# Block 0's ids spread over partitions by TensorE instead of broadcast by DMA, and the second table's comparison moved ahead

## The chip, the cores and the metric

The kernel runs on one NeuronCore of one Trainium2 chip. The metric is the device time of the whole program in microseconds (us). Three runs of the kernel before gave 365.13, 365.53 and 366.86 us, so its median is 365.53 us. Times inside the program come from one profiled execution, counted from the start of its span.

## The reference

It is a recommendation tower. For each of 2048 samples it looks up 26 rows of 128 floats in 26 tables, adds one dense row, takes the dot products of all pairs of these 27 rows, and sends the 351 products with the dense row through three layers:

```python
e = jnp.stack([tbl_0[ids[:, 0]], ..., tbl_25[ids[:, 25]]], axis=1)      # (2048, 26, 128)
combined = jnp.concatenate([e, r_dense_x[:, None, :]], axis=1)
interact = jnp.einsum('bfd,bgd->bfg', combined, combined)
z = interact[:, TRIU_I, TRIU_J]                                         # 351 pairs
h = jnp.concatenate([z, r_dense_x], axis=1)
h = jnp.maximum(h @ W_top1 + b_top1, 0.0)                               # 479 -> 512
h = jnp.maximum(h @ W_top2 + b_top2, 0.0)                               # 512 -> 256
y = h @ W_top3                                                          # 256 -> 1
```

The ids are int32, everything else is float32.

## The kernel before

The 2048 samples are worked through in 8 blocks of C = 256. The 10 smallest tables (8 chunks of 125 rows each, the tenth 10 chunks) live in SBUF. A row of one of them is picked by a matmul with a one-hot matrix: VectorE compares the 256 ids of the block, which must stand alike in all partitions, with the row number of each partition and chunk (`compare`, L743), and TensorE multiplies the table by the result (`pick_rows`, L398 and L399; the table is split into two rounded parts `tab_hi` and `tab_lo`). The ids stand in `idb`, five slots of 128 x 256 int32, and each is filled by a DMA that reads 1 KB from memory once for each partition (`load_idb`, L240). The row numbers stand in a PSUM tile `numbers`. One-hot matrices have three sets of eight slots (`onehot`), used in turn by the tables.

The rows of the other 16 tables are fetched by indirect DMAs that GpSimd (POOL) issues, 32 for a block (`gather`, L358), and TensorE transposes them four at a time (`transpose_rows`, L410).

Block 0 is special, because the tables arrive during it. SyncE (SP) issues the loads of the table units (8 chunks, 500 KB, in two DMAs of 112 and 13 partitions, `load_unit`, L254) into five staging slots. ScalarE (ACT) copies each unit to `tab_hi` (L570) and, rounded, into two PSUM banks named `gram` (L580). VectorE subtracts these from the unit, which gives `tab_lo` (L792). TensorE may pick from table j when unit j is in both parts and its one-hot matrix is there. In block 0 VectorE's program is, by the loop at its end: comparison 0, rests (`table_lo`) 0, rests 1, comparison 1, rests 2, comparison 2, and so on; table 9 has a comparison in two parts and its own last rests of 2 chunks. Each engine executes its instructions in the order in which they are written; nothing is rescheduled. Before table 1 on TensorE stands a group of four transposes (`TURNS`), which waits for the first four gathers. A staging slot is free when unit i - 5 is in both parts.

After the ten tables TensorE computes the pair products of the block (L430), and ACT and VectorE split the MLP's weights, which came through the staging slots as well. In the blocks that follow TensorE also works on the MLP of the block before.

## Time and profile before

| | |
|---|---|
| median of 3 runs | 365.53 us |
| profiled execution, its own time | 365.15 us |
| its span | 363.1 us |
| TensorE (PE) busy | 328.8 us, 91% |
| VectorE (DVE) busy | 236.7 us, 65% |
| GpSimd (POOL) busy | 244.6 us, 67% |
| ScalarE (ACT) busy | 141.6 us, 39% |
| mean granted TensorE clock | 0.981 |

A busy time is that of the whole span, and a mean over stages with different limits. So each stage is to be read by itself: which engine is without a gap there, and which wait ends last. In the lines of the timeline the first column is the start in us, the second the duration, and what stands in brackets at the end is how long the engine had been idle and what ended that.

### The profile page before, as it was taken

Reading aid. Unit: us, or ns where it says so; the run is one execution under the profiler, and the core shown is the slowest. Engines: PE = TensorE matmul, PEld = TensorE weight load, DVE = VectorE, ACT = ScalarE, POOL = GpSimd, SP = SyncE. Lnnn points to the kernel's source line nnn. Section 1 sums busy time; section 2 is a strip of 40 time slices with the busy share of each in tenths; the row PEclk is TensorE's granted clock in tenths of the full one; section 3 lists DMA queues with packets and bytes.
Section 4 is the critical chain, followed back from the end, with each engine's and each line's share of the span. In section 5 each row is a group of like instructions: output and inputs, shape, how many; then the busy total and the mean of one; then the engine's idle time right before and its main releaser. Section 6 shows DMA issues by size and latency. Waiting matters only on the chain.

```text
span 363.1 us, 14398 instructions
## 1 busy us (share of the span) xinstructions
PE 328.8 (91%) x6258; PEld 310.8 (86%) x6258; DVE 236.7 (65%) x217; ACT 141.6 (39%) x307; POOL 244.6 (67%) x264
## 2 busy tenths in 40 slices
PE   0786757999999999999999999999999999998777
PEld 0786646999999998999899998999999999997765
DVE  4899774895469664985489564976389545940131
ACT  3779451343334333343343333343334233333212
POOL 6777777777777777777777777777777777750000
PEclk9999995999999999999999999999999999999989
DMA  6999744753446533684357533763265434811410
GB/s 178 261 260 263 223 102 115 166 153 81 99 111 158 113 79 95 160 131 95 90 142 140 105 83 105 170 125 83 79 146 138 112 87 111 156 44 32 59 40 0
DMA packets 53929, 44.42 MB, mean 122 GB/s; under 512 B 33235, under 2 KB 48080, under 8 KB 53906
## 3 DMA queue, kind: packets, MB, share of 16 engines
q1 hardware_dynamic: 44100, 26.98, 33.5%
q0 software_dynamic: 8192, 16.79, 18.3%
q10 hardware_dynamic: 1614, 0.31, 0.5%
q8 instruction: 18, 0.29, 0.3%
q14 instruction: 5, 0.04, 0.0%
HBM read 38.08 MB, written 5.98 MB: 121 GB/s over the span
## 4 chain that ended last, share of the span: by engine, by line
PE 84%; DVE 8%; issue 4%; DMA 2%; ACT 1%; SPq 1%; ACTq 0%
PE ring_m L398 20%; PE ring_m L399 19%; PE gram L430 14%; PE ring_t L410 8%; PE ring_m L437 5%; DVE onehot L743 5%; PE ring_m L439 4%; PE ring_m L438 4%; DVE tab_lo L792 3%; PE mlp L437 3%; PE mlp L438 2%; PE mlp L439 2%; DMA stage<-in_tbl 2%; SPq L254 0%; PE ring_t L437 0%
## 5 line engine op out<-in xcount | busy, mean ns | idle before, releaser
L358 POOL DMA_INDIRECT rows<-in_tbl,ids_all x256 | 243.7, 952 | 79.1 <-issue 76.2
L743 DVE TENSOR_TENSOR onehot<-idb,numbers 125x2048 fp32r<-125x2048 int32 (+1 forms) x88 | 184.8, 2135 | 30.6 <-PE ring_m L399 28.0
L398 PE MATMUL ring_m<-onehot,tab_hi 125*128 125x256 f32 x656 | 167.8, 294 | 17.2 <-DVE tab_lo L792 12.2
L399 PE MATMUL ring_m<-onehot,tab_lo 125*128 125x256 f32 x656 | 162.7, 286 | 0.0
L398 PEld LDWEIGHTS ring_m<-onehot,tab_hi 125*128 125x128 f32 x656 | 127.8, 195 | 18.8 <-issue 18.6
L399 PEld LDWEIGHTS ring_m<-onehot,tab_lo 125*128 125x128 f32 x656 | 128.1, 195 | 0.1
L564 ACT COPY et<-ring_t 128x512 f32<-128x512 f32 x64 | 42.0, 659 | 63.3 <-PE ring_t L410 61.5
L430 PE MATMUL gram<-et 128*27 128x27 f32 x4096 | 55.5, 197 | 9.8 <-issue 9.6
L430 PEld LDWEIGHTS gram<-et 128*27 128x27 f32 x4096 | 46.6, 110 | 20.6 <-issue 11.6
L558 ACT COPY et<-ring_m 128x256 f32<-128x256 f32 x80 | 27.8, 408 | 50.9 <-PE ring_m L399 50.9
L770 DVE SCALAR_TENSOR_TENSOR h_lo<-ring_m,h_hi 128x256 fp32r<-128x256 f32 x30 | 12.6, 423 | 50.4 <-ACT h_hi L624 50.4
L410 PE MATMUL ring_t<-ident,rows 128*128 128x128 f32 x256 | 40.4, 280 | 1.4 <-DMA rows<-in_tbl,ids_all 0.7
L410 PEld LDWEIGHTS ring_t<-ident,rows 128*128 128x128 f32 x256 | 29.0, 141 | 3.9 <-issue 2.1
L437 PE MATMUL ring_m<-z_lo,w_hi 117*128 117x256 f32 (+1 forms) x90 | 28.5, 317 | 0.0
L439 PE MATMUL ring_m<-z_hi,w_hi 117*128 117x256 f32 (+1 forms) x90 | 25.6, 284 | 0.7 <-issue 0.7
L438 PE MATMUL ring_m<-z_hi,w_lo 117*128 117x256 f32 (+1 forms) x90 | 25.7, 285 | 0.0
L624 ACT ACTIVATE h_hi<-ring_m 128x256 fp32r<-128x256 f32 x30 | 11.6, 386 | 36.0 <-PE ring_m L439 36.0
L601 ACT COPY zc<-gram 128x432 f32<-128x432 f32 x32 | 16.6, 520 | 21.8 <-PE gram L430 20.4
L776 DVE TENSOR_SCALAR h<-h,w3s 128x256 f32<-128x256 f32 x7 | 3.1, 449 | 30.0 <-ACT h L630 30.0
L437 PEld LDWEIGHTS ring_m<-z_lo,w_hi 117*128 117x128 f32 (+1 forms) x90 | 17.3, 193 | 1.4 <-issue 0.8
L438 PEld LDWEIGHTS ring_m<-z_hi,w_lo 117*128 117x128 f32 (+1 forms) x90 | 17.5, 194 | 0.0
L439 PEld LDWEIGHTS ring_m<-z_hi,w_hi 117*128 117x128 f32 (+1 forms) x90 | 17.4, 193 | 0.0
(71 smaller groups left out, 249.9 us busy)
## 6 DMA issues: line engine op xcount, KB each, us to landing
idb<-in_col_ids SPq DMA_DIRECT2D x80, 128.0 KB
scratch<-zc SPq DMA_DIRECT2D x28, 182.2 KB
stage<-in_tbl SPq DMA_DIRECT2D x10, 448.0 KB
rows<-in_tbl,ids_all POOLq DMA_INDIRECT x256
z<-scratch SPq DMA_DIRECT2D x16, 117.0 KB
dense_x<-in_r_dense_x SPq DMA_DIRECT2D x8, 128.0 KB
stage<-in_W_top SPq DMA_DIRECT2D x3, 256.0 KB
z<-scratch SPq DMA_DIRECT2D x7, 104.0 KB
```

The costliest lines, as they stand in the source:

```text
L358: pool.indirect_dma_start(out=rows[:, t, k, :], out_offset=None, in_=tables[f], in_offset=bass.IndirectOffsetOnAxis(ap=ids_all[:, b, t, k: ...
L398: nc.tensor.matmul(out, tab_hi[0:ROWS, FIRST[j] + k, :], chosen[:, k - c, :], start=(k == 0), stop=False)
L399: last = nc.tensor.matmul(out, tab_lo[0:ROWS, FIRST[j] + k, :], chosen[:, k - c, :], start=False, stop=(k == CHUNKS[j] - 1))
L410: last = nc.tensor.transpose(ring_t[(t * TU + u) % 2][:, (f % 4) * P:(f % 4 + 1) * P], rows[:, t, f, :], ident[:, :])
L430: last = nc.tensor.matmul(gram[u][32 * q:32 * q + F, k * F:(k + 1) * F], one, one[:, 0:F], start=True, stop=True)
L437: nc.tensor.matmul(out, w_hi, x_lo, start=start, stop=False)
L438: nc.tensor.matmul(out, w_lo, x_hi, start=False, stop=False)
L439: return nc.tensor.matmul(out, w_hi, x_hi, start=False, stop=stop)
L558: last = nc.scalar.copy(out, src[:, :, :, t, :, :])
L564: nc.scalar.copy(feature(t, NT + 4 * u, nf), ring_t[(t * TU + u) % 2][:, 0:nf * P].rearrange("d (f s e) -> d f s e", f=nf, e=2)).then_inc( ...
L601: nc.scalar.copy(products_out(t, u), products_in(t, u)).then_inc(products_copied, 1)
L743: nc.vector.tensor_tensor(unit_slots(i).rearrange("p n (s r) -> p n s r", r=WIDE), ids, row, ALU.is_equal).then_inc(onehot_ready, 1)
```

## The change

In block 0 the ten broadcasts into `idb` go. One DMA loads the 10 x 256 ids of the resident tables into `ids_first` (ten partitions), ACT turns them into float32 (`ids_float`), and TensorE spreads the ids of table j over all 128 partitions by one float32 matmul per table (`spread_ids`): the stationary operand is column j of the identity, repeated 128 times, so each output row is row j of `ids_float`. The output goes to half a PSUM bank, `mlp` for even j and `spare` for odd j. Comparison j of block 0 reads the ids from there, and the row numbers from a copy in SBUF, `numbers_first`. In the other blocks the ids come from `idb` and the row numbers from `numbers`, as before; `numbers` is now a part of the bank `spare`.

Matmuls 0 and 1 stand at the start of TensorE's program, and matmul j + 2 at the head of `pick_rows(0, j)`, where it waits until comparison j has been made. SP issues the loads of the units without broadcasts and waits for `onehot_ready` between them. VectorE makes comparison 1 before the rests of table 0, and comparison i + 1 after the rests of table i.

```diff
@@ buffers
+        ids_first = sb("ids_first", [NT, C], i32)
+        ids_float = sb("ids_float", [NT, C])
+        numbers_first = sb("numbers_first", [P, sum(sorted(set(CHUNKS))), WIDE])
...
-        numbers = ps("numbers", [P, sum(rowid), WIDE])
+        spare = ps("spare", [P, 512])
+        numbers = spare[:, 0:sum(rowid) * WIDE].rearrange("p (n r) -> p n r", r=WIDE)
...
+        def ids_over_partitions(b, j):
+            if early(b, 1):
+                return spare[:, C:2 * C] if j % 2 else mlp[:, 0:C]
+            return idb[:, j % IDB, :]
@@ sync
             sp.dma_start(ids_all[:, 0, :, :], row_ids[:, 0]).then_inc(ids0_loaded, 16)
-            load_idb(0, 0)
-            load_unit(0)
-            for j in range(1, IDB):
-                load_idb(0, j)
-                load_unit(j)
+            sp.dma_start(ids_first[:, :], col_ids[:, 0:C]).then_inc(ids_first_loaded, 16)
+            for i in range(STAGES):
+                load_unit(i)
             load_dense(0)
             sp.dma_start(ids_all[:, 1:NB, :, :], row_ids[:, 1:NB]).then_inc(ids_loaded, 16)
-            for i in range(IDB, NU):
+            for i in range(STAGES, NU):
                 load_unit(i)
-                if i < NT:
-                    sp.wait_ge(onehot_ready, UNITS_UPTO[i - IDB])
-                    load_idb(0, i)
@@ tensor
+            def spread_ids(j):
+                if j >= 2:
+                    pe.wait_ge(onehot_ready, UNITS_UPTO[j - 2])
+                nc.tensor.matmul(ids_over_partitions(0, j), ident[0:NT, j:j + 1].broadcast_to([NT, P]), ids_float[:, :],
+                                 start=True, stop=True).then_inc(ids_spread, 1)
             def pick_rows(b, j):
+                if early(b, 1) and j + 2 < NT:
+                    spread_ids(j + 2)
...
+            pe.wait_ge(numbers_ready, 2 * len(rowid))
...
+            pe.wait_ge(ids_float_ready, 1)
+            for j in range(2):
+                spread_ids(j)
             pick_rows(0, 0)
@@ scalar
+            act.wait_ge(ids_first_loaded, 16)
+            nc.scalar.copy(ids_float[:, :], ids_first[:, :]).then_inc(ids_float_ready, 1)
             for i in range(NU):
                 table_hi(i)
@@ vector
-                if c == 0:
-                    dve.wait_ge(idb_loaded[j % IDB], (b * (NT // IDB) + j // IDB + 1) * 16)
+                if c == 0 and early(b, 1):
+                    dve.wait_ge(ids_spread, j + 1)
+                elif c == 0:
+                    dve.wait_ge(idb_loaded[j % IDB], ((b - 1) * (NT // IDB) + j // IDB + 1) * 16)
...
-            for i in range(NU):
-                if i == 0:
-                    compare_table(0, 0)
+            compare_table(0, 0)
+            compare_table(0, 1)
+            table_lo(0)
+            for i in range(1, NU):
                 table_lo(i)
-                if 1 <= i < NT:
-                    compare_table(0, i)
+                if i + 1 < NT:
+                    compare_table(0, i + 1)
```

VectorE at the start of block 0 stood before so (L743 is a comparison, L792 the rests of a unit, two instructions each):

```order
L743 TENSOR_TENSOR onehot<-idb,numbers 125x2048
L792 TENSOR_TENSOR tab_lo<-stage,gram 125x512 x4
L743 TENSOR_TENSOR onehot<-idb,numbers 125x2048
L792 TENSOR_TENSOR tab_lo<-stage,gram 125x512 x2
L743 TENSOR_TENSOR onehot<-idb,numbers 125x2048
```

and stands now so (L766 is the comparison, L815 the rests):

```order
L766 TENSOR_TENSOR onehot<-mlp,numbers_first 125x2048
L766 TENSOR_TENSOR onehot<-spare,numbers_first 125x2048
L815 TENSOR_TENSOR tab_lo<-stage,gram 125x512 x4
L766 TENSOR_TENSOR onehot<-mlp,numbers_first 125x2048
L815 TENSOR_TENSOR tab_lo<-stage,gram 125x512 x2
L766 TENSOR_TENSOR onehot<-spare,numbers_first 125x2048
```

Comparison 1 went in front of the rests of tables 0 and 1, and each later comparison in front of the rests of its own table.

TensorE between table 0 and table 1 stood before so (L398 and L399 pick, L410 are the transposes of gathered rows):

```order
L398 MATMUL ring_m<-onehot,tab_hi 128x256
L399 MATMUL ring_m<-onehot,tab_lo 128x256
L410 MATMUL ring_t<-ident,rows 128x128 x4
L398 MATMUL ring_m<-onehot,tab_hi 128x256
L399 MATMUL ring_m<-onehot,tab_lo 128x256
```

and stands now so (L390 is the spreading matmul, here that of table 3):

```order
L413 MATMUL ring_m<-onehot,tab_hi 128x256
L414 MATMUL ring_m<-onehot,tab_lo 128x256
L425 MATMUL ring_t<-ident,rows 128x128 x4
L390 MATMUL spare<-ids_float,ident 128x256
L413 MATMUL ring_m<-onehot,tab_hi 128x256
L414 MATMUL ring_m<-onehot,tab_lo 128x256
```

The spreading matmul of table 3 stands behind the transposes of the first four gathered groups.

## Rows read from the trace of the kernel before

**Rows 1.** The page: busy time, share of the span and instructions.

```profile
PE 328.8 (91%) x6258; PEld 310.8 (86%) x6258; DVE 236.7 (65%) x217; ACT 141.6 (39%) x307; POOL 244.6 (67%) x264
```

**Rows 2.** Stretches: length, busy time of each engine, clock, DMA share, GB/s.

```profile
5.00:10.00 5.00, 0.00 (x0) 0.00 (x0) 3.27 (x3) 2.37 (x4) 3.78 (x5) 1.00 0.98 275
...
15.00:20.00 5.00, 5.00 (x29) 5.00 (x30) 5.00 (x6) 3.25 (x5) 3.78 (x5) 1.00 1.06 260
...
35.00:40.00 5.00, 3.96 (x31) 3.78 (x32) 5.00 (x7) 3.39 (x8) 3.78 (x5) 1.00 1.00 288
```

**Rows 3.** Timeline of VectorE (DVE), block 0: start, duration, what.

```profile
4.92 2.29 DVE L743 TENSOR_TENSOR onehot<-idb,numbers 125x2048 fp32r<-125x2048 int32 x1 [2.52 <-DMA idb<-in_col_ids]
8.94 1.28 DVE L792 TENSOR_TENSOR tab_lo<-stage,gram 125x512 fp32r<-125x512 f32 x2 [1.73 <-ACT gram L580]
11.25 1.28 DVE L792 TENSOR_TENSOR tab_lo<-stage,gram 125x512 fp32r<-125x512 f32 x2 [1.02 <-ACT gram L580]
12.45 2.28 DVE L743 TENSOR_TENSOR onehot<-idb,numbers 125x2048 fp32r<-125x2048 int32 x1
14.65 1.28 DVE L792 TENSOR_TENSOR tab_lo<-stage,gram 125x512 fp32r<-125x512 f32 x2
...
18.04 1.28 DVE L792 TENSOR_TENSOR tab_lo<-stage,gram 125x512 fp32r<-125x512 f32 x2
...
42.40 0.41 DVE L792 TENSOR_TENSOR tab_lo<-stage,gram 125x256 fp32r<-125x256 f32 x1
```

**Rows 4.** Chain of waits that ended last, end of block 0's tables: start, duration, what.

```profile
39.68 2.80 DVE onehot L743 x2
...
42.91 0.36 PE ring_m L398
```

**Rows 5.** Timeline of all engines, start of the program (SPq is SP's queue).

```profile
0.75 0.41 SPq L257 DMA_DIRECT2D ids_all<-in_row_ids  x1
...
2.86 1.10 POOL L358 DMA_INDIRECT rows<-in_tbl,ids_all  x1 [1.38 <-DMA ids_all<-in_row_ids]
...
6.75 0.94 POOL L358 DMA_INDIRECT rows<-in_tbl,ids_all  x1 [0.30 <-issue]
...
9.68 1.04 ACT L570 CAST tab_hi<-stage 125x1024 fp32r<-125x1024 f32 x1 [0.25 <-DMA stage<-in_tbl]
...
12.61 1.04 ACT L570 CAST tab_hi<-stage 125x1024 fp32r<-125x1024 f32 x1 [0.87 <-DMA stage<-in_tbl]
```

**Rows 6.** Timeline of TensorE (PE), tables 0 and 1 of block 0.

```profile
10.48 0.55 PE L398 MATMUL ring_m<-onehot,tab_hi 125*128 125x256 f32 x1 [10.48 <-DVE tab_lo L792]
...
13.82 0.41 PE L399 MATMUL ring_m<-onehot,tab_lo 125*128 125x256 f32 x1
14.94 1.11 PE L410 MATMUL ring_t<-ident,rows 128*128 128x128 f32 x4 [0.71 <-DMA rows<-in_tbl,ids_all]
15.70 0.56 PE L398 MATMUL ring_m<-onehot,tab_hi 125*128 125x256 f32 x1
...
18.90 0.28 PE L399 MATMUL ring_m<-onehot,tab_lo 125*128 125x256 f32 x1
19.02 0.28 PE L398 MATMUL ring_m<-onehot,tab_hi 125*128 125x256 f32 x1
```

**Rows 7.** Timeline, end of the program: two float32 matmuls of 256 columns.

```profile
360.21 1.02 PE L498 MATMUL mlp<-h,w3s 128*1 128x256 f32 x4 [0.66 <-ACT h L630]
```

**Rows 8.** Stretch of these two matmuls (columns of rows 2).

```profile
359.60:361.30 1.70, 1.02 (x4) 0.28 (x4) 0.00 (x0) 0.86 (x3) 0.00 (x0) 1.00 0.00 0
```

**Rows 9.** Timeline of ACT: copy of 256 elements per partition.

```profile
40.51 0.42 ACT L617 CAST dense_hi<-dense_x 128x256 fp32r<-128x256 f32 x1
```

**Rows 10.** Stretches around the change of the granted clock (columns of rows 2).

```profile
52.80:63.05 10.25, 7.74 (x333) 6.94 (x332) 5.36 (x3) 2.24 (x4) 7.81 (x9) 0.50 0.46 109
63.05:349.70 286.65, 278.96 (x5473) 265.29 (x5472) 186.01 (x160) 103.48 (x238) 197.84 (x209) 1.00 0.49 110
```

**Rows 11.** Timeline of DVE: the first comparisons of block 1.

```profile
51.54 6.62 DVE L743 TENSOR_TENSOR onehot<-idb,numbers 125x2048 fp32r<-125x2048 int32 x3
```

More of the change, by code:

```diff
@@ L740, in compare @@
                 shape = [ROWS, n, C // WIDE, WIDE]
-                ids = idb[0:ROWS, j % IDB, :].rearrange("p (o s r) -> p o s r", o=1, r=WIDE).broadcast_to(shape)
-                row = numbers[0:ROWS, first:first + n, :].unsqueeze(2).broadcast_to(shape)
+                ids = ids_over_partitions(b, j)[0:ROWS].rearrange("p (o s r) -> p o s r", o=1, r=WIDE).broadcast_to(shape)
+                row = (numbers_first if early(b, 1) else numbers)[0:ROWS, first:first + n, :].unsqueeze(2).broadcast_to(shape)
                 nc.vector.tensor_tensor(unit_slots(i).rearrange("p n (s r) -> p n s r", r=WIDE), ids, row,
@@ L815, in _ @@
                 first = sum(m for m in rowid if m < n)
-                nc.vector.tensor_copy(numbers[:, first:first + n, :],
-                                      rowid[n][:, :].unsqueeze(2).broadcast_to([P, n, WIDE])).then_inc(numbers_ready, 1)
-            dve.wait_ge(numbers_ready, len(rowid))
-            for i in range(NU):
-                if i == 0:
-                    compare_table(0, 0)
+                for place in (numbers_first, numbers):
+                    nc.vector.tensor_copy(place[:, first:first + n, :],
+                                          rowid[n][:, :].unsqueeze(2).broadcast_to([P, n, WIDE])).then_inc(numbers_ready, 1)
+            dve.wait_ge(numbers_ready, 2 * len(rowid))
+            compare_table(0, 0)
+            compare_table(0, 1)
+            table_lo(0)
+            for i in range(1, NU):
                 table_lo(i)
-                if 1 <= i < NT:
-                    compare_table(0, i)
+                if i + 1 < NT:
+                    compare_table(0, i + 1)
             dense_rest(0)
```

1 line of the change is left out of this document (added).

## The prediction

> **What bounds the kernel now.** I began with the page's busy shares. TensorE is busy for 91% of the span, GpSimd for 67%, VectorE for 65% [rows 1]. The mean hides that the kernel has two regimes, so I read the stretches next. From 63 us on TensorE is busy for 278.96 of 286.65 us [rows 10], and no edit touches what it does there. In block 0's tables VectorE has no gap: 5.00 of 5.00 us from 15 to 20 us and again from 35 to 40 us [rows 2]. The chain of waits says the same: it goes through VectorE up to 42.8 us and only then to TensorE, which starts table 9 at 42.91 us [rows 4]. So the time at which VectorE ends block 0's tables is passed on to all that follows, us for us, and the change is worth what it moves that end.
>
> In VectorE's timeline [rows 3] the steps are regular: from one instruction group to the next the two rests of a unit take 1.20 us (11.25 to 12.45) and a comparison 2.20 us (12.45 to 14.65). It idles 2.52 us before comparison 0, 1.73 us before rests 0 and 1.02 us before rests 1, and then never again until its last rests at 42.40 us.
>
> The DMA engines are the second thing that is full: share 0.98 at 275 GB/s from 5 to 10 us and 1.06 at 260 GB/s from 15 to 20 us [rows 2].
>
> **The change, part by part.**
>
> *The order on VectorE.* Before, rests 3 to 10 and comparisons 3 to 9 are what is left from 18.04 us on [rows 3]. After the change the same set is left when comparison 3 starts. So the gain is 18.04 us less the start of comparison 3, less any stall behind it. What stands before comparison 3 is now: comparison 0, 1, rests 0, 1, comparison 2, rests 2.
>
> *Start of comparison 0.* The ids of ten tables come in one DMA of 10 KB, issued second. The first DMA, issued at 0.75 us, was there at 2.86 us [rows 5], 2.1 us later. The second, issued some 0.45 us later, should land at 3.1 to 3.3 us. ACT's copy of 256 elements takes 0.42 us [rows 9]: 3.6 us. The spreading matmul is in full float32. Two such matmuls of 256 columns took 1.02 us at the end of the program [rows 7], about 0.5 us each, at a granted clock of 1.00, that is 2.4 GHz [rows 8]. In the first 18 us TensorE runs at its lower level, 1.2 GHz, though the clock's column reads 1.00 from 15 to 20 us as well [rows 2]: from the first pick of table 0 to its 16th it is 3.34 us, some 0.21 us a step after a longer first one, while later one of 256 columns follows the other by 0.12 us (18.90 to 19.02) [rows 6]. So a spreading matmul costs 0.85 us of TensorE's time there, and some 1.05 us until its result can be read. Comparison 0 starts near 4.65 us, against 4.92 us now [rows 3]. The two added copies of row numbers on VectorE lie in the idle 2.52 us and cost nothing; without that cover they would cost a few tenths.
>
> *Up to comparison 3, if only VectorE and ACT decide.* 4.65 + 2 x 2.20 = 9.05 us for rests 0 (8.94 now, so moving comparison 1 forward fills the old idle 1.73 us and costs 0.1). Rests 0 end at 10.3 us. Rests 1 no longer wait for the transfer: unit 1 was ready at 9.68 us and unit 2 at 12.61 us [rows 5], 2.9 us for 500 KB of table and 128 KB of ids, and without the broadcasts each unit comes a fifth earlier. ACT's rounded copy of unit 1 needs only the first half of rests 0, so rests 1 start at about 10.4 us, not at 11.25. Then 10.4 + 1.20 + 2.20 + 1.20 = 15.0 us for comparison 3. The gain would be 18.04 - 15.0 = 3.0 us: 2.2 for the comparison that fills idle time and 0.8 for the wait before rests 1.
>
> *The wait that is added.* Comparison 3 now waits for the spreading matmul of table 3. On TensorE this stands behind table 0 and behind the first four transposes. Those wait for four gathers: now TensorE idles for them and starts at 14.94 us [rows 6]. The fourth gather was issued from 6.75 to 7.69 us [rows 5], so it takes 7.2 us from there. Does the change hasten it? The five units that SP issues at once are 2.5 MB. At 260 GB/s [rows 2] less the 50 GB/s that gathers of 64 KB (128 rows of 512 bytes) need at one in about 1.25 us, they keep the engines busy for 12 us, until about 15 us. So gathers meet the same full DMA engines as now, and I take the same 14.94 us. Bounds: the queue's relief by 640 KB of ids in five units (2.5 us at 260 GB/s) could bring them as early as 12.4 us, in which case TensorE's table 0, whose last pick starts at 13.82 us [rows 6], decides; from the other side large table packets alone ahead of them could cost about as much as a unit's 2.4 us, 17.3 us. I take the row's value since nothing in that stretch gets emptier.
>
> The transposes hold TensorE from 14.94 to 15.70 us [rows 6]. The spreading matmul then ends at 15.70 + 1.05 = 16.75 us, and comparison 3 starts at 16.8 us, 1.8 us late. Behind it table 1 is picked at the low clock: 3.4 us from 16.55 us, to 20.0 us. The spreading matmul of table 4 gives its result at 20.6 (if the clock has risen meanwhile) to 21.0 us. VectorE wants it at 16.8 + 2.20 + 1.20 = 20.2 us: another stall of 0.4 to 0.8 us, or none if the clock rises early. I take 0.6. From table 5 on TensorE has a margin: it needs 1.9 us for a table at the high clock, 0.6 for transposes, 0.5 for spreading, 3.0 in all, against VectorE's 3.4 us a table.
>
> What is queued behind the stalled comparison is all of VectorE's block 0, so both stalls count fully: 3.0 - 1.8 - 0.6 = 0.6 us gained.
>
> *The rest.* The comparison's own time: it read ids from SBUF and numbers from PSUM and now the reverse. Both had one operand of each kind. No row shows 2048 elements read from PSUM. The rests read a full operand there, two times 512 elements in 1.20 us [rows 3]; at that rate, start-up of four instructions included, a comparison would take 2.40 us, which is the dear end, 2 us over ten comparisons. At the cheap end I allow 0.1 us less for each, 1 us. I take 2.20 us a step, since these rests are so short that their start-up explains their rate. Ten spreading matmuls add about 3 to 6 us to TensorE, all while it waits for VectorE anyway, except the two above. SP's waits for `onehot_ready` go; the staging slots now set the loads, and no load is late, since VectorE uses a unit every 3.4 us and the DMA brings one in 2.4. The ids of block 1 are wanted at 51.54 us [rows 11] and are issued as before. The weights' units are freed by rests 6 to 8, which with the stalls come up to 1.8 us later than now; they are copied after all picks, so this has several us to hide in.
>
> **A rule of the skill against it.** The four gathers share the DMA engines with SP's loads, and the trace shows that they take 7.2 us from the end of issue while the share is about 1 [rows 2, 5]. The Trainium skill ("DMA: Bandwidth & Descriptors", section Queues, rings and completion order) says that an engine takes its queues in turn and empties a whole packet of descriptors from one before it goes to the next. By that rule the gathers would have to sit out table packets only, of 4 KB pieces, where some of their turns were behind 1 KB pieces of ids; they would come later, as in the second rival below. The trace of before can't tell it, because both kinds of pieces stood ahead of them.
>
> **The sum.** The profiled execution took 365.15 us (span 363.1 and 2.05 around it). Less 0.6 us: 364.55 us. It is 0.38 us under the median of the runs, 365.53 us, and its three runs lie 1.7 us apart. I put the same distance back: 364.9 us, a change of -0.2%. What a measurement can tell from no change is about 0.5%, 1.8 us.
>
> **Rivals.**
>
> *The full gain.* The gathers land before 13.6 us, or the spreading matmul is ready in time in some other way. Then the stall is under 0.6 us, table 4's falls away as well, and the gain is 2 to 3 us: 362.5 to 363.5 us. For it: the broadcasts go, 128 KB of each 628 KB. Against it: table 0's picks keep TensorE until 14.0 us whatever the gathers do, so even then the matmul is ready at 15.8 us and not at 15.0.
>
> *Slower: the gathers are pushed back.* The place is the four transposes before table 1. Each us by which they start later than 14.94 costs VectorE 1 us. The gain is 15.5 us less that start: nothing is left at 15.5 us, and at 17.3 us the kernel is slower by 1.8 us, 367.3 us. For it: TensorE already waits at this point [rows 6], and only large pieces are left ahead of the gathers. Against it: POOL issues them at the same times and total bytes are fewer.
>
> *TensorE's clock takes or gives some.* It was granted at half from 52.80 to 63.05 us after a stretch with gaps, and the first picks of block 1 ran low [rows 10]. At 0.21 instead of 0.12 us a pick, the ten picks before 63 us lost 0.9 us. With the stretch elsewhere, 1 us either way: 363.9 to 365.9 us.
>
> *The change does nothing for the end*, because something other than VectorE ends block 0: 365.5 us. Against it stands the chain [rows 4]; I give it little.
>
> **How the numbers follow.** Forecast case with its clock noise, -0.5 to +1.7 us of gain: 0.50. Full gain, over 1.8 us: 0.32. Pushed back gathers or dearer comparisons, slower by over 1.8 us: 0.12; slower by less than that: 0.06, which counts as the same, as do the 0.05 that I give, within the 0.50, to the case that something other than VectorE ends block 0. So faster by over 0.5%: 0.32, the same 0.56, slower 0.12. The likeliest case alone reaches from 363.8 to 366.0 us. The range for 8 in 10 takes in the full gain, 365.5 - 3.0 = 362.5 us, and gathers that start 1.5 us late, 366.6 us.
>
> **What would show it.** In the changed profile: comparison 0 near 4.65 us; comparison 1 directly behind it and rests 0 at 9.0; rests 1 at 10.4; the transposes of TensorE near 14.9 us; comparison 3 at 16.8 us with an idle time of 1.8 us put down to the spreading matmul; a smaller one before comparison 4; none later; table 9's first pick at 42.3 us instead of 42.91. It would be wrong if comparison 3 started near 15 us (full gain) or after 17.5 us (slower), if a comparison's step were not 2.20 us, or if the first pick of table 9 and the end of the span moved by different amounts, beyond the clock's 1 us.

## The result, and the profile after

The changed kernel is slower: 375.35 us (median of 4 runs, 374.3 to 376.91) against 365.33 us for the kernel before, run beside it (4 runs, 364.53 to 366.86). The ratio is 1.027, with a 95% interval of 1.024 to 1.030. The prediction of 364.9 us missed by 10.5 us, and the time lies 8.8 us above the upper end of its range, 366.6 us. The profiled execution took 374.3 us, with a span of 372.4 us against 363.1 us. All ratios here, and those of the experiments, are formed without the runs that lie more than 1.5% above the fastest run of the same kernel, while a time called a median is that of all its runs.

The page of the changed kernel, to be read against [rows 1]. The first row is busy time, share and instructions; the second is one of the page's DMA queues, with packets, MB and share; the third is TensorE's pair products, with idle time before them at the end.

```profile
PE 338.1 (91%) x6278; PEld 315.9 (85%) x6278; DVE 237.0 (64%) x219; ACT 143.6 (39%) x308; POOL 244.6 (66%) x264
...
q8 instruction: 19, 0.31, 0.3%
...
L445 PE MATMUL gram<-et 128*27 128x27 f32 x4096 | 55.9, 197 | 16.0 <-issue 15.6
```

Only 20 matmuls and 20 weight loads were added. But the products now have 16.0 us of idle time before them, 15.6 of which the profile puts down to issue. The same two rows of the kernel before:

```profile
q8 instruction: 18, 0.29, 0.3%
...
L430 PE MATMUL gram<-et 128*27 128x27 f32 x4096 | 55.5, 197 | 9.8 <-issue 9.6
```

So about 6 of the 9.3 us are idle time before and inside products, and one more packet of instructions came in. The queue's row says what a packet is: 0.31 MB in 19 packets, 16 KB each. I call one of these a page of instructions.

Block 0's tables did nearly what was predicted. VectorE's timeline of the changed kernel (start, duration, what), against [rows 3]:

```profile
4.55 2.29 DVE L766 TENSOR_TENSOR onehot<-mlp,numbers_first 125x2048 fp32r<-125x2048 f32 x1 [1.97 <-PE mlp L390]
6.75 2.28 DVE L766 TENSOR_TENSOR onehot<-spare,numbers_first 125x2048 fp32r<-125x2048 f32 x1
8.95 2.62 DVE L815 TENSOR_TENSOR tab_lo<-stage,gram 125x512 fp32r<-125x512 f32 x4
11.49 2.28 DVE L766 TENSOR_TENSOR onehot<-mlp,numbers_first 125x2048 fp32r<-125x2048 f32 x1
13.69 1.27 DVE L815 TENSOR_TENSOR tab_lo<-stage,gram 125x512 fp32r<-125x512 f32 x2
16.88 2.29 DVE L766 TENSOR_TENSOR onehot<-spare,numbers_first 125x2048 fp32r<-125x2048 f32 x1 [1.92 <-PE spare L390]
```

The loss is behind them. TensorE's timeline of the products of block 0 and the first transposes of block 1, in the kernel before:

```profile
46.32 2.07 PE L430 MATMUL gram<-et 128*27 128x27 f32 x128 [0.79 <-issue]
48.32 0.66 PE L410 MATMUL ring_t<-ident,rows 128*128 128x128 f32 x4
48.91 0.37 PE L430 MATMUL gram<-et 128*27 128x27 f32 x21
52.01 0.56 PE L430 MATMUL gram<-et 128*27 128x27 f32 x43 [2.73 <-issue]
...
55.58 2.07 PE L430 MATMUL gram<-et 128*27 128x27 f32 x127 [0.98 <-issue]
59.19 1.86 PE L430 MATMUL gram<-et 128*27 128x27 f32 x113 [1.54 <-issue]
64.19 0.65 PE L410 MATMUL ring_t<-ident,rows 128*128 128x128 f32 x4
```

and in the changed kernel:

```profile
47.60 1.74 PE L445 MATMUL gram<-et 128*27 128x27 f32 x128 [0.79 <-issue]
49.27 0.66 PE L425 MATMUL ring_t<-ident,rows 128*128 128x128 f32 x4
49.86 0.21 PE L445 MATMUL gram<-et 128*27 128x27 f32 x1
53.97 0.87 PE L445 MATMUL gram<-et 128*27 128x27 f32 x63 [3.90 <-issue]
...
58.11 1.90 PE L445 MATMUL gram<-et 128*27 128x27 f32 x128 [1.25 <-issue]
62.50 2.13 PE L445 MATMUL gram<-et 128*27 128x27 f32 x127 [2.48 <-issue]
66.60 0.30 PE L445 MATMUL gram<-et 128*27 128x27 f32 x5 [1.98 <-issue]
70.42 0.99 PE L425 MATMUL ring_t<-ident,rows 128*128 128x128 f32 x4
```

Read the counts. Before, TensorE stops after 149 products (128 + 21), and then each time about 128 steps further on: 43 products, four transposes and 80 products, then 127 products. The last 113 run to the end. After, it stops after 129, and the fourth stop comes 5 products before the end. A product, like a transpose, is a weight load and a matmul, so 128 of them are 256 instructions, and 40 added instructions make each stop come 20 products sooner: 149 - 20 = 129. Three stops of 5.25 us in all became four of 9.61 us.

The clock adds to it. The stretch in which TensorE had half its clock was 52.80 to 63.05 us before [rows 10]; these are the stretches after (length, busy times, clock, DMA share, GB/s):

```profile
43.90:47.30 3.40, 2.91 (x15) 2.62 (x13) 0.00 (x0) 0.90 (x3) 2.68 (x3) 0.50 0.94 116
...
61.00:71.20 10.20, 6.72 (x153) 6.47 (x153) 0.54 (x1) 1.04 (x2) 7.76 (x9) 0.50 0.42 96
```

The first lies in the picks of table 9, behind a wait of TensorE's transposes for ACT; the second covers the first transposes of block 1. Table 9's low clock is why the products start at 47.60 and not at 46.32 us: its first pick came at 42.96 us, against 42.91 us before [rows 4], but from 44 us on its picks are 0.21 us apart and not 0.12. Block 1 starts 6.2 us later, and block 2 (104.31 against 111.63 us) and block 7 (304.67 against 312.01 us) both 7.3 us. The last block's own products lose as well. Products of the last block before, and after (the two numbers at the end of the first part are start and end):

```profile
L430 PE MATMUL gram<-et x512: 185/191/214, 326.0 to 339.1; 128*27 128x27 f32 x171
```

```profile
L445 PE MATMUL gram<-et x512: 186/192/214, 333.3 to 349.1; 128*27 128x27 f32 x171
```

That is 13.1 us before and 15.8 us after. The idle times put down to issue among these products, those before the MLP's matmuls between them counted in, are 2.6 us before and 5.0 us after, so the added time is again mostly stops. The span ends 9.3 us later: 7.3 us of it are there when block 7 starts, 2.0 us come behind that.

### The profile page after: what moved, and what is told of

It is laid out like the page before. It is cut to its first block, busy times and chain, and to the rows that moved or that the text cites. A ratio compares the mean times of both kernels' runs of the same rounds, so it can differ in the third digit from the quotient of the medians.

```text
span 372.4 us, 14438 instructions
## 1 busy us (share of the span) xinstructions
PE 338.1 (91%) x6278; PEld 315.9 (85%) x6278; DVE 237.0 (64%) x219; ACT 143.6 (39%) x308; POOL 244.6 (66%) x264
## 4 chain that ended last, share of the span: by engine, by line
PE 84%; issue 6%; DVE 5%; DMA 3%; POOL 1%; ACT 1%; ACTq 0%
PE ring_m L413 20%; PE ring_m L414 20%; PE gram L445 14%; PE ring_t L425 8%; PE ring_m L452 5%; PE ring_m L453 4%; PE ring_m L454 4%; DVE onehot L766 3%; PE mlp L452 2%; DMA rows<-in_tbl,ids_all 2%; DVE tab_lo L815 2%; PE mlp L453 2%; PE mlp L454 2%; POOL rows L364 1%; DMA ids_all<-in_row_ids 0%
## 5 line engine op out<-in xcount | busy, mean ns | idle before, releaser
L766 DVE TENSOR_TENSOR onehot<-idb,spare 125x2048 fp32r<-125x2048 int32 (+1 forms) x77 | 161.4, 2137 | 33.7 <-PE ring_m L414 33.7
L413 PE MATMUL ring_m<-onehot,tab_hi 125*128 125x256 f32 x656 | 169.6, 296 | 2.2 <-ACT tab_hi L589 2.2
L445 PE MATMUL gram<-et 128*27 128x27 f32 x4096 | 55.9, 197 | 16.0 <-issue 15.6
L452 PE MATMUL mlp<-h_lo,w_hi 128*128 128x256 f32 x56 | 17.1, 306 | 0.2 <-DVE h_lo L793 0.2
```

Of the source, the lines that this page charges most:

```text
L413: nc.tensor.matmul(out, tab_hi[0:ROWS, FIRST[j] + k, :], chosen[:, k - c, :], start=(k == 0), stop=False)
L445: last = nc.tensor.matmul(gram[u][32 * q:32 * q + F, k * F:(k + 1) * F], one, one[:, 0:F], start=True, stop=True)
L452: nc.tensor.matmul(out, w_hi, x_lo, start=start, stop=False)
L766: nc.vector.tensor_tensor(unit_slots(i).rearrange("p n (s r) -> p n s r", r=WIDE), ids, row, ALU.is_equal).then_inc(onehot_ready, 1)
```

## The experiments: the ends of instruction pages

Theory A: TensorE's instructions come in pages of 16 KB. Products use a page up in some 2 us, a page takes longer than that to come, and so TensorE stops at each page end inside them. The 40 added instructions matter only by moving the page ends. The rivals: the ids' new way costs the time by itself (Theory B), the clock does, lowered by the new waits before tables 1 and 2 (Theory C), or the new order on VectorE does.

**Forty instructions added to the kernel before**

```diff
+            for _ in range(10):
+                nc.tensor.matmul(ring_m[1][0:1, 0:4], ident[:, 0:1], ident[:, 0:4], start=True, stop=True)
             pick_rows(0, 0)
             one_block(0)
```

> The kernel before with ten float32 matmuls of 4 columns added at the start of TensorE's program (each is two weight loads and two matmuls, so 40 instructions), in the 10 us in which TensorE waits anyway. Nothing else differs; ids, order and waits are those of before. Theory A (where TensorE's instruction pages of 16 KB end decides: the pair products of block 0 outrun the loading of their own instructions, and 40 more instructions ahead of them put one more page end inside them): about as slow as the changed kernel, 373 to 376 us, with four idle times inside the block 0 products instead of three, after about 129, 252, 380 and 507 products instead of 149, 272 and 399. Theory B (the ids' new way, its waits or its DMAs make the products slow): 365.3 us as before. Theory C (TensorE's clock, lowered by the new idle times before tables 1 and 2): 365.3 us as well, since those idle times are not there.

Measured: ratio 1.014 (1.009 to 1.020), 371.99 us. Its products:

```profile
48.93 0.21 PE L430 MATMUL gram<-et 128*27 128x27 f32 x1
51.83 0.73 PE L430 MATMUL gram<-et 128*27 128x27 f32 x63 [2.69 <-issue]
...
64.45 0.30 PE L430 MATMUL gram<-et 128*27 128x27 f32 x4 [2.31 <-issue]
68.26 1.06 PE L410 MATMUL ring_t<-ident,rows 128*128 128x128 f32 x4
```

Ten tiny matmuls at a place where TensorE has nothing to do cost half of the loss, less than the 373 to 376 us that I expected, and the stops stand after 129 products, as in the changed kernel.

**128 instructions instead of 40** (the same edit with `range(32)`)

> The kernel before with 32 such matmuls (128 instructions, half a page) at TensorE's start. Theory A: page ends fall 64 products earlier than before, so near products 85, 213, 341 and 469; the first was loaded in time because the table picks in front of it are slow in instructions, three stall, as before: 364 to 368 us, well under the 40-instruction kernel. A theory by which any added instructions cost in proportion says more than that kernel, over 380 us. Theories B and C: 365.3 us.

Measured: 1.001 (0.998 to 1.004). The stops moved again: there are three, after 209, 336 and 464 products, of 0.91, 2.00 and 1.58 us. The first of them:

```profile
51.53 0.60 PE L430 MATMUL gram<-et 128*27 128x27 f32 x47 [0.91 <-issue]
```

A fourth page end lies inside the products, some 128 steps ahead of this stop, near the 85th product. TensorE passed it without a stop: the last packet of instructions before it had moved at 42.3 us, 4 us before the products started. So neither the count of added instructions nor that of page ends inside the products is what costs, but how late the pages come that are wanted there.

**The changed kernel, filled up to a whole page** (54 such matmuls, 216 instructions, so that 40 + 216 = 256; 30 behind the first two spreading matmuls, 24 behind that of table 2)

> The changed kernel with 54 float32 matmuls of 4 columns more (216 instructions), 30 behind the second spreading matmul and 24 behind the third, in idle time of TensorE. With the change's own 40 that makes 256 instructions, one page, so the page ends fall where they do in the kernel before. Theory A: the idle times inside the products are three again, of 5 to 6 us in all, and the kernel takes 364.5 to 366.5 us, up to 1 us more if the pads delay table 0. Theory B: 375 us or more. Theory C: 375 us, since the stalls before tables 1 and 2 stay.

Measured: 0.999 (0.994 to 1.004). The stops are back after 149 products (2.73, 0.99 and 1.58 us), block 1 starts at 64.8 us. The ratio is weaker evidence than the trace: the median of all ten runs is 369.2 us against 366.8 us for the kernel before, 0.7% above it. So that the page ends carry most of the loss is shown, and that they carry all of it isn't.

**Each half of the change alone.** VectorE's new order in the kernel before:

```diff
-                if i == 0:
-                    compare_table(0, 0)
...
+            compare_table(0, 0)
+            compare_table(0, 1)
+            table_lo(0)
+            for i in range(1, NU):
+                table_lo(i)
+                if i + 1 < NT:
+                    compare_table(0, i + 1)
```

> The kernel before with only VectorE's new order (comparisons 0 and 1, rests 0, rests 1, comparison 2, and so on); the ids still come by broadcasts. TensorE's instructions are those of before. Theory A: no stall from spreading matmuls and no moved pages, so the 2.2 us of the comparison that fills idle time are gained, less some tenths because comparison 1 must wait for its broadcast (landed before 7.6 us): 363.0 to 364.0 us. Theories B and C say the same of it, with the clock 1 us either way; if it is slower than 365.3 us, the order itself harms something behind block 0's tables, which none of them says.

Measured: 1.002 (0.998 to 1.005). And the ids' new way with VectorE's old order (the same edit reversed, in the changed kernel):

> The changed kernel with VectorE's old order: the ids come by one DMA and ten spreading matmuls, comparison i stands behind rests i again. TensorE's instructions are those of the changed kernel. Theory A (page ends of TensorE's instructions inside the products): the products keep four or five idle times of 8 to 10 us in all, so the kernel is slow by as much as the kernel before with 40 instructions added, ratio 1.012 to 1.018, 370 to 372.5 us. Theory D (the new order costs some of its own, by ACT's wait for rests 9 and the lowered clock in table 9): the changed kernel is slower than this one by 1 to 3 us. If D is wrong and the ids' way costs it, this one is as slow as the changed kernel, 375 us.

Measured: 1.020 (1.016 to 1.025), with four stops in the products. The ids' new way carries most of the loss. With the new order on top of it the changed kernel has 1.027, so here the order costs another 0.7%, where in the kernel before it costs nothing that can be told. But the order alone should have gained, since with it VectorE ended its tables 1.6 us earlier; that became the second question.

## The experiments: why an earlier end of the tables brings nothing

In the kernel with the new order alone TensorE's transposes behind table 8 waited 2.0 us for ACT, which stood at table 9's rounded copy, waiting for VectorE's rests (2.47 us). Theory D: this wait takes the gain. The edit lets ACT copy the transposes first:

```diff
             for i in range(NU):
+                if i == NU - 1:
+                    step(0, i - LEAD)
                 table_hi(i)
-                if i >= LEAD:
+                if LEAD <= i < NU - 1:
                     step(0, i - LEAD)
```

> The kernel before with VectorE's new order, and on ACT the copies of step 7 (transposed group 3 and picked tables 6 and 7) moved in front of the rounded copy of the last, small unit, which waits for rests 9. Theory D: in the order-only kernel ACT stands waiting for rests 9 until 40.3 us, TensorE waits 2.0 us for ACT's copy before the transposes of table 9, and the clock is lowered for table 9. Now those transposes come directly behind table 8, near 39 us; table 9 starts when rests 10 are ready, near 41.3 us instead of 42.1, 0.8 us earlier, and if the clock is not lowered another 1.9 us: 363 to 365 us against 365.3 of before, ratio 0.994 to 1.0. Rival: the idle time before table 9 is as long as before, only at another place, so the clock still falls and nothing but 0.8 us comes of it, ratio 1.0.

Measured: 1.001 (0.998 to 1.005). The wait went and the products started 1.6 us earlier than before, at 44.73 us, but the first stop in them grew from 2.73 to 3.90 us. Theory D is right on the wait and wrong on its worth. The same edit in the changed kernel with the page ends put back:

> The changed kernel with the 216 padding instructions and ACT's step 7 moved in front of the last unit's rounded copy. By theories A and D together: page ends as in the kernel before, table 9's transposes directly behind table 8, table 9 at 40.8 us or earlier instead of 41.4: 363 to 365 us, ratio 0.993 to 1.0; with the clock still lowered in table 9 it stays near 1.0. Theory B (the ids' way itself is slow) says 375 us.

Measured: 1.011 (1.007 to 1.015). The stops are 3.88, 0.64 and 2.75 us. Here the gathers came late in the profiled run (transposes at 16.8 us, comparison 3 at 19.1 us), which is the prediction's slower rival seen once. Two matmuls of 512 columns put ahead of table 9 in the kernel with the new order and ACT's edit (to see whether the clock is what takes the gain):

> As the kernel with ACT's step 7 moved, with two float32 matmuls of 512 columns more in front of table 9 on TensorE (8 instructions, about 1.7 us of work at the high clock), to keep TensorE at work while it waits for rests 10. If the lowered clock in table 9 is what ate the gain of VectorE's order, the picks of table 9 are 0.12 us apart here, the products start at 44.0 to 44.5 us instead of 46.3, and the kernel takes 362.5 to 364 us, ratio 0.992 to 0.997. If the clock has nothing to do with the idle time, 0.21 us stay and the ratio is 1.0.

Measured: 1.003 (1.000 to 1.005), first stop 3.70 us. The picks of table 9 are 0.12 us apart here, but they were so without the two matmuls too, so the clock in table 9 was not low in either kernel and can't be what took the gain. The 8 added instructions moved the first stop from 149 to 145 products, as pages of 256 instructions ask.

Theory E was that the load of 118 rows of W1, as one transfer, keeps a few of the DMA engines busy and the page waits behind it. The edit splits it in two DMAs of 112 and 6 rows, in three kernels:

> The kernel before with one load split: the third part of the first layer's weights, 118 rows of 2 KB, is loaded as 112 rows and 6 rows. Theory E: as one transfer of 118 rows it runs on few of the 16 DMA engines (in the kernel before only 8 to 12 packets of 2 KB start in half a microsecond from 42 to 44.5 us, and the DMA share falls to 0.46 while much is waiting), everything queued behind it on those engines waits, TensorE's first instruction page of the products too, whose 16 KB packet starts near 49 us in kernels that want it at 45 as in those that want it at 47. Split, the pile is gone by 45 us, the first idle time inside the products falls from 2.7 us to 1 to 1.7 us and the kernel gains 1 to 1.7 us: ratio 0.995 to 0.998. Rival F: the page's start is bound to TensorE's own progress or something else; then nothing changes, ratio 1.0.

> The kernel with VectorE's new order and ACT's step 7 moved (ids by broadcasts), with the same split load. Without the split its products start 1.6 us earlier than before, but their first idle time is 3.9 us instead of 2.7. Theory E: that idle time falls to 1 to 1.7 us, and the 1.6 us of the earlier start stay as well: 361.5 to 363.5 us, ratio 0.988 to 0.995. Rival F: ratio 1.0.

> The changed kernel with the same split load. Theory A with E: the four page ends stay inside the products, so it stays slow, but the first idle time of 3.9 us there becomes 1.5 to 2.5 us: 372 to 374 us, ratio 1.018 to 1.024 against 1.027 without the split. If the late weights were the main cause rather than the page ends, it comes near 367 us.

Measured: 1.002 (0.999 to 1.004), 1.002 (0.998 to 1.005) and 1.028 (1.024 to 1.033), none better than its kernel without the split. Theory E falls. Then all the mends together, with the spreading matmuls ahead of the transposes, so that comparison 3 need not wait for gathers:

> The changed kernel with all that the theories name mended: the spreading matmul of table j + 2 in front of the transposes of table j, so that comparison 3 waits for no gather; 216 padding instructions, so that page ends fall as in the kernel before; ACT's step 7 moved; the load split. Comparison 3 starts at 15.0 to 15.3 us in every run, table 9 at 40 us, products at 43.5 us, 2.8 us earlier than before; with the first idle time at 1.5 us: 361 to 363 us, ratio 0.986 to 0.994. If the full gain of block 0's tables is again given back in the products, ratio 1.0.

Measured: 1.002 (0.999 to 1.005). Products started at 43.77 us, 2.5 us earlier than before, and the first stop in them took 5.35 us. In all kernels so far whose products came between 44 and 48 us the first stop ended at 50.9 to 54.5 us; in the changed kernel with the split load they came at 50.69 us, and it ended at 56.1 us.

What is in the DMA engines until then? The queues from the start of the products to 49.4 us in the kernel before (q1 is SP's, q0 the gathers'; the first row is the sum), and in the 1.6 us that follow:

```profile
DMA packets 328, 0.37 MB, mean 120 GB/s; under 512 B 77, under 2 KB 291, under 8 KB 328
...
q1 hardware_dynamic: 266, 0.22, 51.6%
q0 software_dynamic: 62, 0.15, 16.2%
...
q0 software_dynamic: 97, 0.18, 36.8%
q1 hardware_dynamic: 34, 0.03, 5.4%
q8 instruction: 1, 0.02, 3.9%
```

No instruction packet moves in the first stretch, and q1 moves little there: 0.22 MB in 3.1 us at 51.6% of all engines. These are for the most part the five broadcasts of block 1's ids, issued from 39.10 to 42.85 us in the kernel before and from 40.10 to 42.00 us in the changed one, in pieces of 1 KB. The theory of the broadcasts: the page that the products want first does not begin to come until they have drained. Rival 1: a page costs its time whatever else runs. Rival 2: the broadcasts, moved, hit the next page instead.

**The broadcasts held until the first unit of products is done**, in the kernel before and in the one with the new order and ACT's edit:

```diff
             def block_transfers(b):
+                if early(b, 1):
+                    sp.wait_ge(products_ready, 1)
                 early_idb(b + 1)
```

> The kernel before, with the five broadcasts of block 1's ids held on SP until TensorE has done the first unit of block 0's products (64 of 512 products), so that they no longer run from 39 to 49 us. Theory that TensorE's first stall inside the products (2.73 us in the kernel before, up to 5.35 us where the products start earlier) ends only when those broadcasts have drained: the first of the idle times inside the products falls from 2.7 us to 1.5 or less, the half clock behind it shortens, ratio about 0.994 (363.2 us). Rival, that a page of instructions takes its time from the moment it is wanted, whatever else is in the queues: idle times as in the kernel before (2.7, 1.0, 1.5), ratio 1.000. Rival, that the broadcasts only move and collide with the next page: the first idle time shrinks and the second grows by as much, ratio 1.000.

> The kernel before with the new order of comparisons and rests, ScalarE's last two ahead of table 9 (e5_order_act_step) and the same hold of block 1's broadcasts. In e5_order_act_step the products started 1.6 us earlier and their first idle time grew from 2.7 to 3.9 us. Theory of the broadcasts: first idle time 1.5 us or less, so that the earlier start is kept: ratio about 0.988 (361 us). Rival, that the page of instructions costs its time anyway: first idle time 2.7 or more, ratio 0.998 to 1.001.

Measured: 1.017 (1.012 to 1.022) and 1.016 (1.010 to 1.023). TensorE's products in the second:

```profile
48.16 0.57 PE L432 MATMUL gram<-et 128*27 128x27 f32 x43 [1.31 <-issue]
...
56.20 2.03 PE L432 MATMUL gram<-et 128*27 128x27 f32 x127 [5.69 <-issue]
62.80 1.71 PE L432 MATMUL gram<-et 128*27 128x27 f32 x113 [4.57 <-issue]
```

and its queues from 44.2 to 48 us (first row) and from 50 to 53.9 us (the rows behind):

```profile
q8 instruction: 1, 0.02, 2.1%
...
DMA packets 344, 0.35 MB, mean 89 GB/s; under 512 B 52, under 2 KB 329, under 8 KB 344
...
q1 hardware_dynamic: 313, 0.28, 58.3%
q0 software_dynamic: 31, 0.06, 8.7%
```

The first page now came at once and its stop fell from 3.90 to 1.31 us. The second, wanted when the broadcasts ran, did not come in 3.9 us, and its stop took 5.69 us. In the kernel before with the hold the two stops are 1.34 and 6.08 us, in place of 2.73 and 0.98 us:

```profile
60.76 2.08 PE L432 MATMUL gram<-et 128*27 128x27 f32 x127 [6.08 <-issue]
```

This moving of the stop makes the case: the broadcasts lengthen the stop at whichever page end they lie on. That a page can't begin to come until they have drained is not so: these are the queues in the 2.1 us from 53.9 us on, and the missing packet moved beside q1:

```profile
q1 hardware_dynamic: 160, 0.14, 81.7%
...
q8 instruction: 1, 0.02, 2.6%
```

And in the kernel with 128 instructions one moved at 42.3 us beside the broadcasts. How they hold a page up is open. My forecast of the ratios (0.994 and 0.988) was wrong; rival 2 had the mechanism right, and its size was larger than I wrote.

**The broadcasts taken out of the products.** In the changed kernel the slots of `idb` are unused in block 0, so the ids of block 1 can come early, among the tables:

```diff
             for i in range(STAGES, NU):
                 load_unit(i)
+                if i < STAGES + IDB:
+                    load_idb(1, i - STAGES)
...
             def block_transfers(b):
-                early_idb(b + 1)
+                if not early(b, 1):
+                    early_idb(b + 1)
```

> The changed kernel with nothing but block 1's first five id broadcasts issued behind units 5 to 9 of the tables. The page ends stay where they are, after 129, 252, 380 and 507 products. Theory of the broadcasts: the first of the four idle times (3.9 us) falls to about 1.5, the other three stay: ratio 1.015 to 1.02 (371 to 372.5 us). Rival, that the broadcasts do not matter: 1.027 as the changed kernel.

Measured: 1.015 (1.011 to 1.019), 370.19 us against the 375.35 us of the changed kernel. This is what was expected (1.015 to 1.02). Stops of 0.92, 1.52, 1.40 and 2.54 us, 6.38 us in place of 9.61: the first lost 2.98 us, and the three behind it changed by 0.3 to 1.1 us each, 0.25 us in all. The same with the page ends put back, ACT's edit and the spreading ahead of the transposes:

> The changed kernel with: block 1's first five id broadcasts issued behind units 5 to 9 of the tables (their buffers are unused in block 0 there), the spreading matmuls ahead of the transposes, 54 small fp32 matmuls (216 instructions, so that the added instructions come to one whole page of 256 and the page ends stand where they stood), and ScalarE's last two ahead of table 9. Theory of the broadcasts: products start at 44 to 45 us and their first idle time is 1.5 us or less: ratio 0.985 to 0.99 (360 to 361.5 us). Rival, that the page costs its time anyway: ratio 0.998 to 1.002 as in e12_after_ahead_pad_act_split. Rival, that broadcasts among the loads of the tables delay those by as much as they delayed the first ten in the kernel before: DVE's rests wait for ScalarE and units, products not before 46 us, ratio 1.00.

Measured: 0.993 (0.989 to 0.996), 361.79 us, against 365.28 us for the kernel before on the same chip. That is faster than before, by less than expected (0.985 to 0.99). Its products:

```profile
49.09 0.56 PE L450 MATMUL gram<-et 128*27 128x27 f32 x43 [0.66 <-issue]
...
52.50 2.00 PE L450 MATMUL gram<-et 128*27 128x27 f32 x127 [0.67 <-issue]
56.08 1.84 PE L450 MATMUL gram<-et 128*27 128x27 f32 x113 [1.58 <-issue]
61.09 0.65 PE L430 MATMUL ring_t<-ident,rows 128*128 128x128 f32 x4
```

They started at 45.74 us, only 0.6 us earlier than before (in the profiled run the gathers came late, and VectorE waited 2.10 us before comparison 4), and yet block 1 starts 3.1 us earlier, because the stops are 2.91 us in place of 5.25.

**What each mend is worth.** Only the page ends and the broadcasts, then ACT's edit on top:

> The changed kernel with the page ends put back (54 small fp32 matmuls, as e3_after_pad216) and block 1's five id broadcasts issued behind units 5 to 9 of the tables. If both causes add up, this is e3_after_pad216 (0.999) less what the broadcasts cost there (4.4 us between the changed kernel and e16_after_ids1_early, 1.2 per cent): three idle times in the products of about 0.7, 0.7 and 1.6 us, ratio 0.988 to 0.993 (361 to 363 us). Rival, that the gain of e15_after_ids1_early_all came from ScalarE's order or the spreading ahead of the transposes: ratio 0.997 to 1.0.

> The same with ScalarE's last two taken out ahead of table 9, so that the transposes behind table 8 no longer wait 2 us. Theory that block 0's tables now do pass on what they gain: products start 1.5 us earlier than in e17_after_ids1_early_pad216 and the blocks behind keep it: ratio 0.985 to 0.990 (360 to 361.5 us). Rival, that the next thing late (the pages themselves, some 3.5 us each for 2.1 us of products) takes it again: equal to e17_after_ids1_early_pad216 within 0.3 per cent.

Measured: 1.000 (0.998 to 1.003) and 0.995 (0.992 to 0.998). Both miss what I expected (0.988 to 0.993, and 0.985 to 0.990). The profiled run of the first, one of its slower ones (368.39 us, where the median is 366.83), shows where: the first stop is short, but the two behind it are long again.

```profile
49.75 0.57 PE L451 MATMUL gram<-et 128*27 128x27 f32 x43 [0.78 <-issue]
...
53.97 1.96 PE L451 MATMUL gram<-et 128*27 128x27 f32 x127 [1.55 <-issue]
58.90 1.88 PE L451 MATMUL gram<-et 128*27 128x27 f32 x113 [2.98 <-issue]
```

So with both causes mended the miss of 2.7% is gone, but it is no sum of two fixed prices: mending the broadcasts was worth 1.2% with four page ends inside and nothing that the ratios show with three (0.999 without it, 1.000 with it; 0.6% if the medians of all runs are taken, 369.2 us over 366.8 against 366.8 over 366.5). What sets the length of the later stops isn't settled. The second took 0.67 us in one kernel and 1.55 us in another, with no broadcast near. The third took 1.58 and 2.98 us, and there three more broadcasts were under way, those of tables 5 to 7 of block 1, which these edits left where they were and which SP issued from 53.2 and 53.8 us on. ACT's edit, worth nothing while the broadcasts hid it, is worth about 0.6% once they are gone; the two intervals just touch, so its size is loose.

## Why the prediction was wrong, point by point

- *VectorE's steps up to comparison 4*: right. Comparison 0 at 4.55 us (4.65 predicted), rests 0 at 8.95 (9.05), a step of 2.20 us, comparison 3 at 16.88 us with 1.92 us of idle time put down to the spreading matmul (16.8 and 1.8), and 0.66 us before comparison 4 (0.6). The place of the wait and its cause came from the order on TensorE. That its end was hit within 0.1 us is in part luck: the transposes started 0.57 us later than predicted, and from there comparison 3 took 1.37 us, not 1.86, as the four transposes took 0.66 us, where [rows 6] has 1.11, and the spreading matmul gave its result sooner.
- *The gathers*: predicted unchanged at 14.94 us, they ended TensorE's wait at 15.51 us. The rule of the Trainium skill that was weighed there ("DMA: Bandwidth & Descriptors", section Queues, rings and completion order) pointed to later, and this agrees in sign; but in other kernels with the new ids the same transposes started between 14.5 and 16.8 us, so one run doesn't decide it. That each us costs VectorE one holds and is too low if anything: transposes at 14.50, 15.51 and 16.81 us gave comparison 3 at 15.82, 16.88 and 19.11 us.
- *"Ten spreading matmuls add about 3 to 6 us to TensorE, all while it waits for VectorE anyway"*: this step failed. Their time was indeed hidden. Their 40 instructions were not: they moved the page ends (1.014 by themselves). What the sum put at nothing measured 4.4 us in block 0's products alone (stops of 9.61 us in place of 5.25). The row that could have warned was in the profile before: 9.6 us of idle time before the products, put down to issue, with 2.73, 0.98 and 1.54 us of it at every 128th product.
- *"The time at which VectorE ends block 0's tables is passed on to all that follows, us for us"*: this failed too. VectorE ended about 0.4 us earlier, where I had summed 0.6, and table 9's first pick came at 42.96 us, not at 42.3. The transposes in front of it waited 2.08 us for ACT, and then most of its picks ran at half the clock. So the first pick moved by 0.05 us and the end of the span by 9.3, which is one of the signs that the prediction had named for being wrong. Even where the wait was mended most of the gain went into the first stop of the products, since the broadcasts hold back the page that it waits for. The chain of waits shows only what ended last, not what stands close behind it.
- *The clock, 1 us either way*: too little. Half clock came behind the stops inside the products and reached into block 1 (until 71.2 us, where it had ended at 63.05), and a second stretch of it lay in table 9.
- *From 63 us on "no edit touches what it does there"*: failed by some 2 us. The page ends moved in the last block as well, and its products took 15.8 us in place of 13.1.
- *Rivals*: none of the four held the mechanism. The slower one, late gathers, was real but worth 0.6 us here. My sum asked for each added instruction how long it takes, and not what its presence does to the stream it is in.

The Trainium skill ("Runtime: NRT & Kernel Launch", section Instruction fetch mechanics) says that instructions are fetched in blocks of 16 KiB, 256 instructions, over a DMA queue of the engine's own, and that crossing a block's end is "mostly hidden". The blocks agree with the trace: 0.31 MB in 19 packets, stops 128 products apart. The cost doesn't: 0.64 to 6.08 us at the page ends inside block 0's products at which TensorE stopped. Where slower work stands between the products it does agree. These are the queue of pages and the products in the kernel before, from 64 to 105 us:

```profile
q8 instruction: 6, 0.10, 1.1%
...
L430 PE MATMUL gram<-et 128*27 128x27 f32 x512 | 6.5, 195 | 0.5 <-issue 0.5
```

Six pages came there for 0.5 us of stops: among picks of 0.12 us, 128 matmuls last some 15 us. From 105 to 310 us of the kernel before, where the loop runs over the same instructions again for blocks 2 to 6, a single page came. One pass has some 1,560 of TensorE's instructions, six pages, so TensorE kept nearly all of them from one pass to the next. A queue of its own does not mean engines of its own, as the held broadcasts show.

## What to carry to other kernels

Before adding or moving instructions on an engine, look whether the profile has idle time put down to issue in a dense stretch of small instructions, and count the instructions between two such stops. If the count is the same each time, these are page ends, and any instruction added ahead, however cheap or hidden, moves them; try a filling up to a whole page to tell a page effect from a real one. A page end costs only where its page is not there yet, so moving it can also cost nothing. Keep slow transfers of small pieces (here broadcasts of 1 KB) out of stretches in which an engine uses up its instructions fast, and when a stall is removed, check what the next engine waits for before counting the gain.

## What the runs showed of the hardware

- A page of 16 KB holds 256 instructions of TensorE. In streams of small products it is used up in some 2 us. In the fastest kernel, with no broadcast in the queues until 54 us, products resumed at 49.09, 52.50 and 56.08 us, so one page came 3.4 to 3.6 us after the other, and the stops at the page ends were 0.66 to 1.58 us.
- Five broadcasts of 128 KB, issued within 2 to 4 us, hold the engines at 52% to 58% of their time while their queue moves 0.22 MB in 3.1 us and 0.28 MB in 3.9 us, some 70 GB/s; from 5 to 10 us all queues together move 275 GB/s [rows 2]. The first stop in the products was 2.34 to 5.35 us where the five stood ahead of it in the queues (0.91 us in the kernel with 128 instructions), and 0.66 to 1.34 us where they didn't.
- Ten matmuls of 4 columns, 40 instructions, made a kernel of 365 us slower by 1.4%, and with 128 instructions at the same place no difference was found.
- TensorE keeps more than a page or two: for blocks 2 to 6, five passes over some 1,560 of its instructions in 205 us, one page of 256 came.
